# First attention of a two-layer network in another order of work

## The edit

The order of work in layer 0's attention changes; no arithmetic is added but one unread matmul of 256 columns. On TensorE the values are projected directly behind the keys, and the two halves of the gate projection go between the scores. VectorE centres the value weights earlier, GpSimd splits them ahead of the point where the decays are known. ScalarE copies the turned keys as soon as each half is there, with the Silus and three ring chunks between; ring chunks 3 and 4 are rounded at the end of the attention, chunk 5 after the router's first copy, and chunks 6 and 7 after the routing weights have been transposed. GpSimd's subtractions of chunks 3 and 4 wait for the second half of the normalised input. The identity matrix is loaded ahead of the first weights.

```diff
-EARLY, SOON = 2, 5
+EARLY, SOON = 3, 5
...
     def sync(sp):
...
+        sp.dma_start(con[:, 0:P], dram["con"][:, 0:P]).then_inc(s["ident_in"], 16)
         sp.dma_start(w.raw[:, :, 0:W0V], dram["w0"][:, :, 0:W0V]).then_inc(s["wa_in"], 16)
-        sp.dma_start(con[:, 0:P], dram["con"][:, 0:P]).then_inc(s["ident_in"], 16)
...
     def gpsimd(pool):
...
-        pool.wait_ge(s["gate_last"], 2)
+        pool.wait_ge(s["wv_cen"], KC)
         pool.tensor_copy(w.hi[:, :, W0V:W0G], w.raw[:, :, W0V:W0G]).then_inc(s["wv_hi"], 1)
         pool.wait_ge(s["wv_hi"], 1)
         lows(slice(W0V, W0G)).then_inc(s["wv_lo"], 1)
+        pool.wait_ge(s["gate_last"], 2)
         pool.wait_ge(s["wo_in"], 16)
         wo.split(pool, s["wo_hi"], 1, s["wo_lo"])
...
     def scalar(act):
...
         act.activation(v_sb[:, :, :], bank(6, 2).rearrange("p (i d) -> p i d", i=NT), ACT.Copy).then_inc(s["v_sb"], 1)
-        for h in range(KC):
+        stream.high(act, 0)
+
+        def ends(f):
+            act.wait_ge(s["kd_psum"], f + 1)
+            act.activation(kd[:, CH * f:CH * (f + 1), :], bank(6 + f)[:, 0:HT].rearrange("p (i d) -> p i d", i=CH), ACT.Copy).then_inc(s["kd"], 1)
+
+        def gate(h):
             act.wait_ge(s["g_psum"], h + 1)
             act.activation(sg[:, h, :], bank(4 + h), ACT.Silu, bias=cols[:, 1 + h:2 + h]).then_inc(s["silu_g"], 1)
-        for c in range(EARLY):
-            stream.high(act, c)
+
+        ends(0)
+        act.preload_act_table_set(SILU_SET)
+        gate(0)
+        stream.high(act, 1)
+        ends(1)
+        stream.high(act, 2)
+        gate(1)
         act.preload_act_table_set(LN_EXP_SET)
-        for f in range(2):
-            act.wait_ge(s["kd_psum"], f + 1)
-            act.activation(kd[:, CH * f:CH * (f + 1), :], bank(6 + f)[:, 0:HT].rearrange("p (i d) -> p i d", i=CH), ACT.Copy).then_inc(s["kd"], 1)
-        for c in range(EARLY, RING):
-            stream.high(act, c)
...
         root(1)
         high(1)
+        for c in range(EARLY, SOON):
+            stream.high(act, c)
...
     def vector(dve):
...
-        low_rank_rest(0)
         dve.wait_ge(s["wv_mean"], 2)
         dve.tensor_scalar(wv_mean[:, :, :], wv_mean[:, :, :], 1.0 / DV0, None, ALU.mult).then_inc(s["wv_mean"], 1)
+        dve.wait_ge(s["wv_mean"], 3)
+        centred(0)
+        low_rank_rest(0)
+        centred(1)
         low_rank_rest(1)
         dve.wait_ge(s["wr_in"], 32)
         negative(0)
-        dve.wait_ge(s["wv_mean"], 3)
-        centred(0)
         negative(1)
-        centred(1)
...
     def tensor(pe):
...
         keep_clock(pe, bank(7), at[0][:, 0, :], at[0][:, 0:4, :], 3)
+        keep_clock(pe, bank(7)[:, 0:2 * P], at[0][:, 0, :], at[0][:, 0:2, :], 1)
...
         project(bank(3), W0K).then_inc(s["k_psum"], 1)
-        pe.wait_ge(s["wg_lo"], 1)
         pe.wait_ge(s["gate_abs"], 2)
-        for h in range(KC):
-            project(bank(4 + h), W0G + h * P).then_inc(s["g_psum"], 1)
         pe.wait_ge(s["wv_lo"], 1)
...
         scores(0)
         ends_turned(0)
+        pe.wait_ge(s["wg_lo"], 1)
+        project(bank(4), W0G).then_inc(s["g_psum"], 1)
         scores(1)
         ends_turned(1)
         scores(2)
+        project(bank(5), W0G + P).then_inc(s["g_psum"], 1)
         pe.wait_ge(s["kd"], 2)
...
 def experts(..., rounded, look, ahead, before=(), after=()):
...
         act.activation(lgT[:, :], bank(7)[0:2 * n_exp, 0:n], ACT.Copy).then_inc(s["lgT"], 1)
+        for c in before:
+            stream.high(act, first_chunk + c)
...
         act.activation(wT[:, :], bank(7)[0:WR, :].bitcast(bf16)[:, 0:n], ACT.Copy).then_inc(s["wT"], 1)
+        for c in after:
+            stream.high(act, first_chunk + c)
...
-                experts0 = experts(..., golden_route, range(RING, CH0), 5, 4)
+                experts0 = experts(..., golden_route, range(RING, CH0), 5, 4, (SOON,), range(SOON + 1, RING))
...
                     def _(pool):
...
-                        for c in range(SOON):
+                        for c in range(EARLY):
                             stream.low(pool, c, 3)
                         pool.wait_ge(experts0["xhat"], 2)
-                        stream.low(pool, SOON)
+                        for c in range(EARLY, SOON + 1):
+                            stream.low(pool, c)
                         pool.wait_ge(experts0["routed"], 1)
                         for c in range(SOON + 1, RING):
                             stream.low(pool, c)
```

More of the change, by code:

```diff
@@ L587, in linear_attention, with experts @@
     return {"sync": sync, "gpsimd": gpsimd, "scalar": scalar, "vector": vector, "tensor": tensor, "added": added}
-def experts(nc, ctx, kept, tag, x, tiles, psum, con, conb, stream, first_chunk, chunks, small, n_exp, route_weights, rounded, look, ahead):
+def experts(nc, ctx, kept, tag, x, tiles, psum, con, conb, stream, first_chunk, chunks, small, n_exp, route_weights, rounded, look, ahead, before=(), after=()):
     n = tiles * P
@@ L1538, in build @@
                 rotary_weights, load_rotary_weights, split_rotary_weights = load_rotary(nc, layer1, temporary, lasting, dram)
-                experts0 = experts(nc, temporary, first, "x0", x, NT, psum, con, conb, stream, 0, CH0, small[0], E0, golden_route, range(RING, CH0), 5, 4)
+                experts0 = experts(nc, temporary, first, "x0", x, NT, psum, con, conb, stream, 0, CH0, small[0], E0, golden_route, range(RING, CH0), 5, 4, (SOON,), range(SOON + 1, RING))
                 def load_router(sp, layer):
```

## The program it belongs to

```python
q = x @ Wq
k = x @ Wk * scaling
gk = jax.nn.log_sigmoid(x @ Wkg1 @ Wkg2 + bkg2) / NORM_GK
v = x @ Wv
g = x @ Wg + bg
# in chunks of 128 tokens, for each head:
gkc = jnp.cumsum(gk, axis=-2)
qd = q * jnp.exp(gkc)
kd = k * jnp.exp(gkc[..., -1:, :] - gkc)
A = jnp.einsum('bhnid,bhnjd->bhnij', qd, k * jnp.exp(-gkc))
o_intra = jnp.einsum('bhnij,bhnjv->bhniv', jnp.where(mask, A, 0.0), v)
# the scan over the chunks: o1 = qd_c S ; S = decay_last * S + kd_c^T v_c
o = o_inter + o_intra
o = (o - mu) / jnp.sqrt(var + EPS)
o = jax.nn.silu(g) * o
return o @ Wo
...
x = x + _L0_attn_ref(_layernorm(x), ...)
x = x + _L0_ffn_ref(_layernorm(x), ...)     # 8 experts, all computed, weighted by a routing
x = x + _L1_attn_ref(_layernorm(x), ...)
x = x + _L1_ffn_ref(_layernorm(x), ...)
```

## Baseline

| what | before |
|---|---|
| median of 3 runs | 276.67 us |
| lowest, highest | 275.46, 276.75 us |
| profiled execution, its time | 276.33 us |
| profiled execution, its span (slowest core) | 274.5 us |
| PE busy | 244.0 us (89%) |
| DVE busy | 184.3 us (67%) |
| ACT busy | 125.6 us (46%) |
| POOL busy | 109.8 us (40%) |

### Profiler output for the unedited kernel

The page is one execution under the profiler, slowest core; times in us unless marked ns, Lnnn a source line. Parts: engine busy times, 40 slices in busy tenths (PEclk is TensorE's granted clock), DMA queues, the critical chain, the costliest instruction groups (busy, mean ns, idle before and its releaser), DMA issues.

```text
span 274.5 us, 4550 instructions; the slowest of 8 cores (270.7 to 274.5 us)
## 1 busy us (share of the span) xinstructions
PE 244.0 (89%) x1673; PEld 192.0 (70%) x1681; DVE 184.3 (67%) x411; ACT 125.6 (46%) x248; POOL 109.8 (40%) x103
## 2 busy tenths in 40 slices
PE   7798598799999999996799699998979399999995
PEld 2677475487787888896386365554638299999994
DVE  3786375849796878561885867873676959854473
ACT  2474936134435353331322348567527027666441
POOL 6414770020998525300140033263605307988400
PEclk9799779999999999999599989999999989999999
DMA  5999100393023233238100000000039401661001
GB/s 142 275 330 297 78 2 0 110 291 70 0 63 111 65 108 90 85 115 233 57 0 0 0 2 0 4 1 0 2 92 268 158 0 60 174 175 57 2 0 38
DMA packets 10165, 24.41 MB, mean 89 GB/s; under 512 B 1824, under 2 KB 3360, under 8 KB 10016
## 3 DMA queue, kind: packets, MB, share of 16 engines
q1 hardware_dynamic: 10144, 24.13, 30.1%
HBM read 23.86 MB, written 0.26 MB: 88 GB/s over the span
## 4 chain that ended last, share of the span: by engine, by line
PE 37%; DVE 11%; ACT 2%; issue 1%; DVEq 0%; ACTq 0%
PE psum L70 8%; PE psum L71 7%; PE psum L72 7%; PE psum L1399 2%; PE psum L1374 2%; PE psum L1415 2%; PE psum L1402 2%; DVE a_mx L1233 1%; DVE a_rinv L1253 1%; PE psum L795 1%; PE psum L1377 1%; PE psum L1404 1%; PE psum L79 1%; DVE x_ms L969 1%; PE psum L1350 1%
## 5 line engine op out<-in xcount | busy, mean ns | idle before, releaser
L163 POOL TENSOR_TENSOR ring_lo<-ring_raw,ring_hi 128x256 fp32r<-128x256 f32 (+1 forms) x71 | 82.1, 1186 | 110.8 <-ACT ring_hi L157 83.7
L70 PE MATMUL psum<-x_xT_hi,ring_hi 128*128 128x256 f32 (+1 forms) x166 | 57.5, 346 | 5.3 <-DVE x_gat L725 4.7
L71 PE MATMUL psum<-x_xT_lo,ring_hi 128*128 128x256 f32 (+1 forms) x166 | 54.3, 327 | 0.0
L72 PE MATMUL psum<-x_xT_hi,ring_lo 128*128 128x256 f32 (+1 forms) x166 | 54.2, 327 | 0.0
L660 ACT ACTIVATE x_sil<-psum 128x256 f32<-128x256 f32 (+1 forms) x41 | 18.8, 467 | 51.7 <-PE psum L72 51.6
L725 DVE TENSOR_TENSOR x_gat<-psum,x_sil 128x256 f32<-128x256 f32 (+1 forms) x41 | 21.5, 526 | 28.0 <-PE psum L72 25.3
L751 DVE TENSOR_TENSOR x_h_lo<-x_h,x_h_hi 128x256 fp32r<-128x256 f32 (+1 forms) x41 | 38.7, 943 | 1.2 <-ACT x_h_hi L674 1.1
L70 PEld LDWEIGHTS psum<-x_xT_hi,ring_hi 128*128 128x128 f32 x166 | 32.2, 194 | 7.9 <-issue 4.8
L157 ACT ACTIVATE ring_hi<-ring_raw 128x768 fp32r<-128x768 f32 x41 | 33.6, 841 | 2.7 <-DMA ring_raw<-in_f 2.7
L72 PEld LDWEIGHTS psum<-x_xT_hi,ring_lo 128*128 128x128 f32 x166 | 32.0, 193 | 2.9
L71 PEld LDWEIGHTS psum<-x_xT_lo,ring_hi 128*128 128x128 f32 x166 | 32.0, 193 | 2.3
(11 more groups left out here) (303 smaller groups left out, 436.2 us busy)
## 6 DMA issues: line engine op xcount, KB each, us to landing
ring_raw<-in_f SPq DMA_DIRECT2D x41, 384.0 KB, 4.4
l_rope<-in_rope SPq DMA_DIRECT2D x1, 1090.0 KB, 11.4
e_sel<-in_sel SPq DMA_DIRECT2D x1, 800.0 KB, 14.1
l_w_raw<-in_w SPq DMA_DIRECT2D x1, 768.0 KB, 6.0
con<-in_con SPq DMA_DIRECT2D x1, 528.5 KB, 8.0
x<-in_x SPq DMA_DIRECT2D x2, 256.0 KB, 4.3
a_w_raw<-in_w SPq DMA_DIRECT2D x1, 512.0 KB, 7.1
e_sel<-in_sel SPq DMA_DIRECT2D x1, 512.0 KB, 8.6
```

What stands on the lines that cost most here:

```text
L70: pe.matmul(out, w_hi, x_hi, start=first, stop=False, skip_group_check=True)
L71: pe.matmul(out, w_hi, x_lo, start=False, stop=False, skip_group_check=True)
L72: return pe.matmul(out, w_lo, x_hi, start=False, stop=last, skip_group_check=True)
L163: last = pool.tensor_tensor(self.of(c).lo[:, part], self.of(c).raw[:, part], self.of(c).hi[:, part].bitcast(f32), ALU.subtract)
```

## Timing with the edit

The kernel now needs 1.0% more time.

The changed kernel took 279.43 us (median of 4; 278.91 to 296.43) against 276.06 us before (median of 4), a ratio of 1.0102 with a 95% interval of 1.0065 to 1.014: slower by 1%. Forecast were 273.5 us and a faster kernel. Executions and cores in which one die ran at a lower clock than the other, such as the one of 296.43 us, are left out of what follows. The profiled execution took 278.91 us, with a span of 277.1 us on its slowest core, core 1 (before: 276.33 and 274.5, core 4).

What follows compares the result with a forecast made beforehand. Where the change acts, TensorE was taken to wait for ScalarE's copy of the turned keys. 276.67 - 5.8 - 0.3 + 2.2 + 0.9 = 273.7; predicted 273.5 us, range 270.3 to 276.2.

Steps and rivals of the forecast that it cites:

- The attention's gain: Layer 0's attention: scores no longer wait for the turned keys' copy, and gate projections fill gaps; gain 5.8 us.
- The start: Start of layer 0: the earlier identity and the extra clock matmul may give 0.3 us more.
- The routing: Routing before the experts: GpSimd's chunks 3 to 5 beside VectorE delay it; named only in the slow case, without own size.
- worst case: Clock halved for 6 us behind chunk 8's wait (3 us lost), routing delayed, attention gain only 3.5 us: 279 us.
- The wait for chunk 8: Expert layer: GpSimd starts chunks 6 and 7 at 70.6 instead of 68.39, adding 2.2 us where TensorE is full.
- The clock behind it: Expert layer, behind TensorE's wait of 2.9 us: the clock may halve for some us, an expected 0.9 us lost.

## Review

### Why the prediction was wrong

The kernel became 1% slower (279.43 us against 276.06, ratio 1.0102) where 273.5 us was forecast. **The main cause: rounding ring chunks 6 and 7 behind the routing instead of during the attention made GpSimd late for chunk 8, so TensorE waited 3.0 to 3.3 us instead of 0.3 to 0.6, and on part of the cores its clock was halved behind the wait.** With these two roundings alone moved into ScalarE's idle time between the expert layer's Silus, and all else of the change kept, the kernel was 1% faster than before (ratio 0.9898, interval 0.984 to 0.9956) and the wait was 0.4 to 0.6 us. On one chip, with the identity loaded behind the first weights in both, moving them took the kernel from 287.76 to 288.53 us down to 283.56 and 283.91.

That loss was forecast, in kind and nearly in size. What the forecast missed most is the start. Up to the end of layer 0 it stood at -3.0 us, and the mean over the eight cores came to +1.0: of these 4.0 us the start holds 1.8, the routing 0.7, the attention 0.6, the clock 0.5 and the wait 0.4.

- **The attention's gain, forecast as 5.8 us: right, 0.6 short.** From the second half of the decayed keys to the attention's last sum the mean core took 20.00 us instead of 25.24, a gain of 5.2 us. TensorE no longer waits for the turned keys, and the halved clock behind that wait, which all eight cores had before, is gone on all eight.
- **The start, forecast as 0.3 us better: the step that failed, and in sign.** The decayed keys came at 24.36 us instead of 22.82, 1.5 us later: 0.4 of it up to the first transposed copy of the input (9.78 us instead of 9.34), 1.1 behind it. The forecast counted that the identity and an extra clock matmul come sooner, and took VectorE's times behind them from the old trace. It left out that the scaling of the value weights' means and their first centring now stand ahead of the rest of the low-rank product, for which TensorE waits before the gates, and that GpSimd subtracts there. This line of the changed kernel, core 1, shows VectorE, and the next one GpSimd:

```profile
13.11 1.39 DVE L370 TENSOR_TENSOR a_w_raw<-a_w_raw,a_wv_mean 128x256 f32<-128x256 f32 x1
...
12.95 1.27 POOL L239 TENSOR_TENSOR a_w_lo<-a_w_raw,a_w_hi 128x512 fp32r<-128x512 f32 x1
```

  The same centring took 0.42 us before; here it ends about 0.3 us behind GpSimd's instruction. But the collision alone is not new. On core 7 before (the first two lines), the scaling took 1.01 us instead of 0.17, behind the first rest (`a_kg_lo`); on core 5 of the changed kernel (the last two) the scaling took 1.21 and the centring 0.43, and the rest comes after both:

```profile
11.91 0.42 DVE L357 TENSOR_TENSOR a_kg_lo<-psum,a_kg_hi 128x256 fp32r<-128x256 f32 x1
12.25 1.01 DVE L379 TENSOR_SCALAR a_wv_mean<-a_wv_mean 128x16 f32<-128x16 f32 x1
...
12.38 1.21 DVE L388 TENSOR_SCALAR a_wv_mean<-a_wv_mean 128x16 f32<-128x16 f32 x1
...
13.97 0.42 DVE L367 TENSOR_TENSOR a_kg_lo<-psum,a_kg_hi 128x256 fp32r<-128x256 f32 x1
```

  From the start of ScalarE's rounding of the low-rank product to the start of that rest it took 0.42 us on every core before and 0.9 to 2.3 in the changed kernel, so what costs is that the held instruction now stands ahead of the one that TensorE needs. About 0.2 us of the start's loss is the order of the two loads: with the identity put back, the keys came at 23.48 us, against 23.71 on the same chip in the kernel with the two roundings moved. With the old order of VectorE the gates came 1.3 us sooner than in that kernel, counted from the first transposed copy, and the keys only 0.3, as GpSimd then lay on VectorE's scan. Two other executions with the new start had the keys at 23.7 and 23.1 us on the mean core, and one more with the old start at 22.7, so the loss was below 1.5 us there. On three cores of this execution the clock was also low between 8 and 20 us (0.72 against 0.86 to 1.00 before), but that is not the whole: the cores at 1.00 in that stretch had the keys at 22.0 to 22.2 us before (three) and at 23.2 to 24.2 in the changed kernel (five).
- **The routing, not in the sum: 0.7 us.** GpSimd's subtraction of chunk 5 now runs beside the routing. On core 5, VectorE before, then VectorE and GpSimd in the changed kernel:

```profile
58.13 0.18 DVE L893 TENSOR_SCALAR x_z<-x_ez 128x32 f32<-128x32 f32 x1 [0.30 <-ACT x_ez L881]
...
53.96 0.92 DVE L908 TENSOR_SCALAR x_z<-x_ez 128x32 f32<-128x32 f32 x1 [0.30 <-ACT x_ez L896]
...
53.01 1.83 POOL L163 TENSOR_TENSOR ring_lo<-ring_raw,ring_hi 128x768 fp32r<-128x768 f32 x1 [0.50 <-ACT ring_hi L157]
```

  A clamp and addition over 32 columns that took 0.18 us takes 0.92, and ends as GpSimd's instruction ends. It took 0.91 to 0.93 us on all eight cores. The forecast named this collision only in its worst case.
- **The wait for chunk 8, forecast as 2.2 us more: right in mechanism, sized 0.4 too small.** Routing to chunk 8 took 20.41 us instead of 17.78, 2.6 more. GpSimd starts 2.2 us later against the routing, as forecast, and its cast of the next layer's weights took 1.93 us instead of 1.48: on core 1 it began at 71.12 us, beside a VectorE subtraction that ran from 69.61 to 71.73, and before it was VectorE's subtraction that began second and was held (1.25 us instead of 0.68).
- **The clock behind it, forecast as 0.9 us: too small where it counts.** The mean core lost 1.35 us, but the time is that of the slowest core. The one that ended last took 49.0 us from chunk 8 to the end of layer 0, and the cores whose clock held took 46.3 to 46.4, so it lost 2.6. With TensorE filled by 13 unread matmuls during the same wait, all eight took 46.3 to 46.6 us, and the kernel came to 0.997 of the one before.

The account on the mean core up to the end of layer 0: -5.2 (attention) + 1.5 (start) + 0.7 (routing) + 2.6 (wait) + 1.4 (clock) = +1.0 us, where -3.0 was forecast. The slowest core ended layer 0 at 134.46 us instead of 132.21, 2.25 later, and the span grew by 2.6 us. The rounding was thus foreseen as a cost of 3.1 us, and weighed 4.0 on the mean and over 5 on the slowest core. The forecast's worst case, 279 us, lies close to the measured time partly by luck: it had the halved clock and the collision in the routing, but a gain of 3.5 us in the attention where 5.2 came, and no loss at the start.

The Trainium skill, in "SBUF — State Buffer", section "Who interferes with whom", says that a VectorE instruction with two inputs in SBUF contends with a GpSimd instruction that reads SBUF, as do some with one input in a two-port mode, and that the one that issues second blocks for the whole of the other. The trace agrees: the centring, 1.39 us instead of 0.42, the clamp and addition over 32 columns, 0.92 instead of 0.18, and the scan in the run with VectorE's old order, 1.64 instead of 0.69, all began while a GpSimd instruction ran and outlasted it.

The Trainium skill, in "TensorE: Matmul & The Clock Gate", section "What's actually happening", says that the array's clock has two states, full speed when TensorE is busy and half when it has been idle. The trace agrees behind this wait: 0.39 us for a matmul of 512 columns on the cores whose clock held, 0.63 on the others, with starts 0.23 and 0.43 us apart.

What stays open: why, of eight cores that waited 3.0 to 3.3 us alike, five saw the clock fall behind it (two of them for longer), and how much of the start's loss is the VectorE order alone, since undoing it only moved the collision. No run puts back both that order and GpSimd's old place for the value weights, behind the decays. The share of the routing's collision was not isolated by a run of its own either.

### What to carry to other kernels

Work that is moved off a busy engine's path is only free if the engine behind it in the chain has slack: follow it to its last consumer, here from ScalarE's rounding through GpSimd's subtractions to TensorE, before counting the gain. A wait of TensorE costs itself and may cost its clock, on some cores only, and the slowest core sets the time; where the wait can't be removed, unread matmuls can hold the clock, as 13 of them did here on all eight cores. When small VectorE work is put beside long GpSimd instructions, price it by when the GpSimd instruction ends and not by its own length, and put ahead of it what TensorE waits for.

### What the runs showed of the hardware that was not expected

A VectorE instruction of 0.18 us took 0.92 beside a GpSimd subtraction, five times its own length, though it touches 32 columns. In one execution the same wait of 3 us left the clock at 1.00 on three cores and halved it for a while on five, for a cost of 1.6 us on three of them and 2.6 on two. And the second layer's clock differed from core to core in the same code: on cores 0 to 3 of one execution (the kernel before with the two roundings late) it was 0.95 to 0.99, on cores 4 and 5 0.80 and 0.81. The reason is not shown. This row, of the kernel with the clock held, is of a core whose first layer ran at 1.00 (core 6):

```profile
140.00:270.00 130.00, 121.14 (x841) 93.72 (x842) 79.46 (x182) 60.90 (x129) 51.28 (x50) 0.80 0.17 53
```
